# A decoder's second layer in another cyclic order, with one block of products per tile and three norms and one scaling on ACT

**Profile.** The page is one execution under the profiler, slowest core; times in us unless marked ns, Lnnn a source line. Parts: engine busy times, 40 slices in busy tenths (PEclk is TensorE's granted clock), DMA queues, the critical chain, the costliest instruction groups (busy, mean ns, idle before and its releaser), DMA issues.

```text
span 432.3 us, 7249 instructions
## 1 busy us (share of the span) xinstructions
PE 340.5 (79%) x2292; PEld 243.0 (56%) x2292; DVE 290.3 (67%) x742; ACT 213.3 (49%) x622; POOL 184.5 (43%) x255
## 2 busy tenths in 40 slices
PE   2999999899999937898799938998786778865121
PEld 1888887567665624484689725665554444543000
DVE  3658677467777486758355354457887989776993
ACT  1331332699889612305355202676674657752422
POOL 1400181731344222005777177455646426433772
PEclk9999999999999785899999985799896989867555
DMA  7990000500000060002787422111011000000001
GB/s 243 329 366 4 0 2 8 188 3 2 14 12 14 14 218 14 12 2 97 233 291 218 135 77 83 49 52 50 12 39 36 2 12 1 14 14 0 12 13 37
DMA packets 20213, 31.60 MB, mean 73 GB/s; under 512 B 3920, under 2 KB 12496, under 8 KB 20048
## 3 DMA queue, kind: packets, MB, share of 16 engines
q1 hardware_dynamic: 17104, 22.74, 15.5%
q0 software_dynamic: 3072, 8.39, 6.6%
HBM read 24.84 MB, written 6.29 MB: 72 GB/s over the span
## 4 chain that ended last, share of the span: by engine, by line
PE 58%; DVE 20%; issue 8%; DMA 5%; POOL 5%; ACT 4%; SPq 0%; DVEq 0%; ACTq 0%; POOLq 0%
PE scores L455 8%; PE bank L465 6%; PE scores L241 5%; PE bank L241 5%; PE bank L477 4%; PE bank L253 3%; PE scores L1048 3%; POOL e_x L1311 3%; PE bank L1390 3%; DMA e_x<-h_dram,c_slot 2%; DVE ln_st L162 2%; PE bank L486 2%; DVE x_sb L1299 2%; DVE t_nm L549 2%; PE bank L620 2%
## 5 line engine op out<-in xcount | busy, mean ns | idle before, releaser
L511 ACT ACTIVATE t_pb<-scores,t_nm 128x128 f32<-128x128 f32 x256 | 73.9, 385 | 38.2 <-DVE t_nm L549 38.1
L170 POOL TENSOR_SCALAR ln_ve<-ln_mv 128x1 f32<-128x1 f32 x48 | 13.1, 272 | 125.1 <-DVE ln_mv L164 124.9
L549 DVE TENSOR_REDUCE t_nm<-scores 128x4 f32<-128x512 f32 x64 | 43.8, 686 | 28.2 <-PE scores L455 28.1
L455 PE MATMUL scores<-t_km,t_qT 32*128 32x256 f32 x256 | 47.7, 450 | 0.7 <-ACT t_pb L511 0.5
L1311 POOL DMA_INDIRECT e_x<-h_dram,c_slot x32 | 30.9, 965 | 36.1 <-DVE c_slot L1285 26.6
L465 PE MATMUL bank<-ident,t_pb 128*128 128x128 f32 x256 | 45.1, 305 | 0.9 <-ACT t_pt L518 0.6
L518 ACT COPY t_pt<-bank 128x512 f32<-128x512 f32 x64 | 38.6, 603 | 9.1 <-PE bank L465 9.1
L1325 POOL DMA_INDIRECT w<-ye_dram,c_grow x32 | 32.1, 1004 | 17.3 <-DMA ye_dram<-w 9.6
L465 PEld LDWEIGHTS bank<-ident,t_pb 128*128 128x128 f32 x256 | 33.0, 157 | 10.5 <-issue 5.6
L559 POOL TENSOR_TENSOR t_km<-t_kf,parity 128x256 f32<-128x256 f32 x24 | 15.5, 660 | 39.6 <-PE scores L455 21.7
L172 POOL TENSOR_TENSOR ln_rstd<-ln_ve,half_pow 128x1 f32<-128x1 f32 x48 | 28.7, 599 | 4.0
(11 more groups left out here) (253 smaller groups left out, 770.8 us busy)
## 6 DMA issues: line engine op xcount, KB each, us to landing
ye_dram<-w SPq DMA_DIRECT2D x16, 256.0 KB, 2.9
e_w<-in_we SPq DMA_DIRECT2D x1, 2048.0 KB, 12.5
scratch<-in_we SPq DMA_DIRECT2D x1, 2048.0 KB, 9.1
t_km<-in_we SPq DMA_DIRECT2D x1, 2048.0 KB, 9.7
scratch<-in_we SPq DMA_DIRECT2D x4, 512.0 KB, 5.8
w<-in_w SPq DMA_DIRECT2D x1, 1280.0 KB, 8.3
x_sb<-in_x SPq DMA_DIRECT2D x4, 256.0 KB, 5.3
ctxT<-in_ctxT SPq DMA_DIRECT2D x1, 1024.0 KB, 7.2
```

Of the source, the lines that this page charges most:

```text
L455: mm = pe.matmul(score_banks(n)[:, i], att.qT[rows, b % 2, j // 2, :], att.km[rows, b % 2, j // 2 if b < BATCH else 0, :, :], start=True, ...
L511: act.activation(att.pb[:, n % 2, i, :], score_banks(n)[:, i // 2, i % 2, :], ACT.Exp, bias=att.nm[:, b % 2, h:h + 1]).then_inc(T.P, 1)
L549: v.tensor_reduce(att.nm[:, b % 2, CH * j:CH * (j + 1)].rearrange("p (s h) -> p s h", s=2), score_banks(n), AX.X, ALU.max, negate=True).th ...
```

**Old kernel.**

| what | value |
|---|---|
| median of 3 runs | 435.73 us (433.97 to 435.89) |
| the profiled execution: its time, its span | 434.31 us, 432.3 us |
| busy over the span: PE, DVE, ACT, POOL | 340.5, 290.3, 213.3, 184.5 us |
| chain that ended last: PE, DVE, issue | 58%, 20%, 8% of the span |
| granted TensorE clock, mean | 0.87 of full speed |

**Computes.**

```python
x = x + L0_attn(layernorm(x))           # gated recurrence over the tokens
x = x + L0_xattn(layernorm(x), ctx)     # 16 heads over ctx, int8 fake quantisation
x = x + L0_ffn(layernorm(x))            # 32 experts, top 4, and a shared FFN
x = x + L1_attn(layernorm(x))           # 16 heads, 8 kv heads: softmax(q k^T / 4) v, then wo
x = x + L1_xattn(layernorm(x), ctx)     # WKV recurrence: k = layernorm(x), v = ctx
x = x + L1_ffn(layernorm(x))            # int8 product

# WKV, per batch and channel, over the tokens
no = max(o, u + kt); A = exp(o - no); E = exp(u + kt - no)
y = (A * p + E * vt) / (A * q + E)
no2 = max(w + o, kt); A2 = exp(w + o - no2); E2 = exp(kt - no2)
p, q, o = A2 * p + E2 * vt, A2 * q + E2, no2

# the int8 product
scale = max(max|x|, 1e-7) / 127
q = clip(round(x / scale), -128, 127)
out = (q @ weight.T) * scale * w_scale + bias      # float16
```

**Modification.** The four step functions and the four tails are replaced by one step function per engine, walked over cycles `c` to the last tile's end. A tile's keys, values and query are written by one run of products into three parts of bank 7, one cycle ahead of its scores, and copied out from there. Attention's division comes one cycle after the scores, the output product and the recurrence's input two after, the recurrence's scans three, its quotient and residual four, the quantisation five and the int8 product six. `sum`, `reciprocal`, `numerator`, `quotient` and the two scans are issued separately. The three norms run on ACT as `rstd * x + shift`, and POOL computes `shift = -mean * rstd` in a third small operation beside the two of `rstd`. The scaling of the last quantisation moves from DVE to ACT. `fill` waits for what emptied banks 6 and 7 last.

```diff
+        def pool_rstd_shift(g, n, b):
+            i, (ln, before) = n * BATCH + b, counts(n, b)
+            steps = before + b
+            g.wait_ge(ln.mv, before + 1)
+            g.tensor_scalar(ln_ve[:, i:i + 1], ln_mv[:, i, 1:2], LN_EPS, None, ALU.add).then_inc(ln.ve, 1)
+            g.wait_ge(ln.ve, steps + 1)
+            g.tensor_tensor(ln_rstd[:, i:i + 1], ln_ve[:, i:i + 1], half_pow[:, 0:1], ALU.pow).then_inc(ln.ve, 1)
+            g.wait_ge(ln.ve, steps + 2)
+            g.tensor_scalar(ln_shift[:, i:i + 1], ln_mv[:, i, 0:1], ln_rstd[:, i:i + 1], -1.0,
+                            ALU.mult, ALU.mult).then_inc(ln.rstd, 1)
+        def act_norm(act, n, b, out):
+            i, (ln, before) = n * BATCH + b, counts(n, b)
+            act.wait_ge(ln.rstd, before + 1)
+            act.activation(out, x_sb[:, b, :], ACT.Identity, bias=ln_shift[:, i:i + 1],
+                           scale=ln_rstd[:, i:i + 1]).then_inc(ln.h, 1)
...
+        def pe_d_products(pe, b):
+            n = BATCH + b
+            fill(pe, 7, T.qT, KC * (n + 1))
+            pe.wait_ge(T.hT, n + 1)
+            for at, w in ((0, wk1), (1, wv1)):
+                for k in range(KC):
+                    left, right = (w[:, k, :], att.hT[:, b % 2, k, :]) if at == 0 else (att.hT[:, b % 2, k, :], w[:, k, :])
+                    pe.matmul(bank[7][:, in_products(at)], left, right, start=(k == 0), stop=(k == KC - 1))
+            for c in range(KC):
+                for k in range(KC):
+                    mm = pe.matmul(bank[7][:, D + c * P:D + (c + 1) * P], wq1[:, k, c * P:(c + 1) * P],
+                                   att.hT[:, b % 2, k, :], start=(k == 0), stop=(k == KC - 1))
+            mm.then_inc(T.K, 1)
+        def pe_d_back(pe, b):
+            if b < BATCH - 1:
+                fill(pe, 7, T.o, BATCH + b + 1)
+            else:
+                pe.wait_ge(T.P, 2 * HEADS * BATCH)
+            pe_back(pe, BATCH + b)
...
+        def act_d_norm(act, b):
+            act.wait_ge(T.hTp, BATCH + b - 1)
+            act_norm(act, 3, b, att.h[:, b % 2, :])
+        def act_d_enter(act, b):
+            act.wait_ge(T.hTp, BATCH + b + 1)
+            act.wait_ge(T.K, BATCH + b - 1)
+            act.copy(att.hT[:, b % 2], bank[6][:, 0:D].rearrange("p (k n) -> p k n", k=KC)).then_inc(T.hT, 1)
+        def act_d_keys(act, b):
+            n = BATCH + b
+            act.wait_ge(T.K, n + 1)
+            act.wait_ge(T.km0, n)
+            act.wait_ge(T.km1, BATCH)
+            act.copy(att.kf[:, 0, :], bank[7][:, in_products(0)]).then_inc(T.kf, 1)
+        def act_d_query(act, b):
+            n = BATCH + b
+            act.wait_ge(T.v1, n + 1)
+            act.wait_ge(T.S, GROUPS * (n - 1))
+            act.activation(att.qT[:, b % 2], bank[7][:, in_products(2)].rearrange("p (c n) -> p c n", c=KC),
+                           ACT.Copy, scale=ATT_SCALE).then_inc(T.qT, KC)
...
+        def dve_d_values(v, b):
+            n = BATCH + b
+            v.wait_ge(T.kf, kf_count(n, 0))
+            v.wait_ge(T.O, GROUPS * (n - 2))
+            v.tensor_copy(att.v1[:, n % 3, 0:KV_HEADS, 0:HD],
+                          bank[7][:, in_products(1)].rearrange("p (h d) -> p h d", h=KV_HEADS)).then_inc(T.v1, 1)
...
+        def pe_d_step(pe, c):
+            def of(b, part, *more):
+                if 0 <= b < BATCH:
+                    part(pe, *more, b)
+            def block(part, b, j):
+                if 0 <= b < BATCH:
+                    part(pe, BLOCKS + GROUPS * b + j)
+            block(pe_scores, c, 0)
+            of(c - 6, pe_f_product)
+            block(pe_turn, c - 1, 2)
+            of(c + 1, pe_d_enter)
+            block(pe_values, c - 1, 1)
+            block(pe_scores, c, 1)
+            of(c - 2, pe_d_leave_turn)
+            of(c - 4, pe_e_out)
+            block(pe_values, c - 1, 2)
+            block(pe_turn, c - 1, 3)
+            of(c - 2, pe_d_leave)
+            of(c + 1, pe_d_products)
+            of(c - 5, pe_f_turn)
+            block(pe_values, c - 1, 3)
+            block(pe_scores, c, 2)
+            block(pe_turn, c, 0)
+            block(pe_scores, c, 3)
+            of(c - 1, pe_d_back)
+            block(pe_turn, c, 1)
+            of(c - 2, pe_e_in)
+            block(pe_values, c, 0)
+        def act_d_step(act, c):
+            def of(b, part, *more):
+                if 0 <= b < BATCH:
+                    part(act, *more, b)
+            def block(part, b, j):
+                if 0 <= b < BATCH:
+                    part(act, BLOCKS + GROUPS * b + j)
+            block(act_exp, c, 0)
+            block(act_turned, c - 1, 3)
+            of(c - 5, act_f_whole)
+            of(c - 3, act_e_ratio)
+            block(act_exp, c, 1)
+            of(c + 1, act_d_keys)
+            if 0 <= c - 1 < BATCH:
+                act_back(act, BATCH + c - 1)
+            of(c + 1, act_d_query)
+            block(act_turned, c, 0)
+            of(c - 2, act_e_norm)
+            of(c - 5, act_f)
+            block(act_exp, c, 2)
+            of(c - 2, act_e_keys)
+            of(c - 4, act_f_norm)
+            block(act_turned, c, 1)
+            if c - 5 < BATCH - 1:
+                of(c - 5, act_f_out)
+            of(c + 2, act_d_norm)
+            block(act_exp, c, 3)
+            of(c + 2, act_d_enter)
+            block(act_turned, c, 2)
+            of(c - 2, act_e_relus)
+            of(c - 1, act_d_leave)
+            of(c - 2, act_e_states)
+        def dve_d_step(v, c):
+            def of(b, part, *more):
+                if 0 <= b < BATCH:
+                    part(v, *more, b)
+            def block(part, b, j):
+                if 0 <= b < BATCH:
+                    part(v, BLOCKS + GROUPS * b + j)
+            block(dve_maximum, c, 0)
+            of(c - 4, dve_e_quotient)
+            of(c - 5, dve_f_in)
+            of(c + 2, dve_d_combined)
+            block(dve_maximum, c, 1)
+            of(c - 4, dve_e_residual)
+            of(c - 3, dve_e_clamp)
+            of(c - 4, dve_e_left)
+            of(c + 2, dve_stats, 3)
+            of(c - 2, dve_d_leave)
+            of(c - 3, dve_e_states)
+            of(c - 2, dve_d_left)
+            of(c - 3, dve_e_products)
+            of(c + 1, dve_d_values)
+            block(dve_maximum, c, 2)
+            of(c + 3, dve_d_combining)
+            block(dve_maximum, c, 3)
+            of(c - 3, dve_e_sum)
+            of(c - 3, dve_e_numerator)
+            of(c - 1, dve_d_attended)
+            of(c - 3, dve_e_reciprocal)
+            of(c - 2, dve_e_maxima)
+        def pool_d_step(g, c):
+            def of(b, part, *more):
+                if 0 <= b < BATCH:
+                    part(g, *more, b)
+            def gather(b, k):
+                if 0 <= b < BATCH:
+                    pool_c_gather(g, b, [k])
+            of(c - 3, pool_e_kv)
+            of(c - 3, pool_e_rv)
+            of(c - 2, pool_rstd_shift, 4)
+            if 0 <= c + 1 < BATCH:
+                key_copies(g, BATCH + c + 1, 0, T.km0)
+            of(c + 2, pool_rstd_shift, 3)
+            gather(c + 4, 0)
+            of(c - 4, pool_rstd_shift, 5)
+            gather(c + 4, 1)
+            if c - 5 < BATCH - 1:
+                of(c - 5, pool_f_residual)
+            gather(c + 4, 3)
+            gather(c + 4, 2)
+        E = sems("e", "hTp kT ov e rel a2 e2 z r kv rv p q num den y yTp res zero")
         take = views(scratch)
         f_h = take([P, 2, D])
...
-        def dve_e_norm(v, e):
+            v.memset(plus_round[:, :], ROUND).then_inc(E.zero, 1)
+            v.wait_ge(E.zero, 10)
+        def act_e_norm(act, e):
             if e >= 2:
-                v.wait_ge(E.hTp, e - 1)
-            norm(v, 4, e, f_h[:, e % 2, :])
+                act.wait_ge(E.hTp, e - 1)
...
@@ -1673,37 +1684,49 @@
             v.wait_ge(E.a2, e + 1)
             v.wait_ge(E.e2, e + 1)
             v.tensor_tensor_scan(flat(f_q), flat(f_a2), flat(f_e2), 0.0, ALU.mult, ALU.add).then_inc(E.q, 1)
+        def dve_e_products(v, e):
             v.wait_ge(E.kv, e + 1)
             v.tensor_tensor_scan(flat(f_p), flat(f_a2), flat(f_kv), 0.0, ALU.mult, ALU.add).then_inc(E.p, 1)
-        def dve_e_reciprocal(v, e):
+        def dve_e_sum(v, e):
             v.wait_ge(E.r, e + 1)
             v.wait_ge(E.q, e + 1)
             v.tensor_tensor(f_den, f_q[:, :, 0:SEQ], f_r, ALU.add).then_inc(E.den, 1)
-            v.wait_ge(E.den, e + 1)
-            v.reciprocal(f_rd, f_den).then_inc(E.rd, 1)
-        def dve_e_quotient(v, e):
+        def dve_e_reciprocal(v, e):
+            v.wait_ge(E.den, 2 * e + 1)
+            v.reciprocal(f_rd, f_den).then_inc(E.den, 1)
+        def dve_e_numerator(v, e):
             v.wait_ge(E.rv, e + 1)
             v.wait_ge(E.p, e + 1)
             if e >= 1:
                 v.wait_ge(E.yTp, e)
             v.tensor_tensor(f_num, f_p[:, :, 0:SEQ], f_rv, ALU.add).then_inc(E.num, 1)
+        def dve_e_quotient(v, e):
             v.wait_ge(E.num, e + 1)
-            v.wait_ge(E.rd, e + 1)
```

(126 more changed lines are left out.)

208 lines of the change are left out of this document (10 added, 198 removed).

**Effect.** Change in run time: -5.9%.

The change takes 410.66 us in the median of four runs (409.29 to 417.09), against 435.81 us before. The ratio is 0.9413, with a 95% interval of 0.9348 to 0.9478. On the chip of the first experiments it took 413.97 us against 436.65 us (ratio 0.9501, 0.9441 to 0.956). The profile shown here as "after" is of that second visit, with a span of 411.6 us, since the first profile is of a run that a lower granted clock made longer (417.09 us, clock 0.872), and such runs stand in the medians and are left out of the ratios.

The account below looks back on a forecast made before the run. The prediction took DVE as nearest to a limit in the second layer, with PE's list tied to it. From 435.7 us it took 8 for DVE's work and 8 for the products, added 2 at the start: 422 us, range 409 to 434.

Parts of the forecast that it names:

- 8 us for the DVE work that goes to ACT: Second layer: scalings and norms leave DVE; 8 us counted as on the path, in the stretches with all stages.
- 13 us of DVE operations and waits: Second layer: scalings 4.1 us, norms 4.0 and 2.6, waits for POOL's reciprocal root 2.3; 8 us counted.
- A busy share of 12.16 in 13 us: Second layer with every stage running: DVE nearest to a limit, against 10.16 us for PE and 8.71 for ACT.
- 8 us for one run of products: PE's list: the values' copy leaves PE's way; 8 of the query products' 18.2 us wait counted as gain.
- the rest of the order: PE's list: the order was said not to free PE's other waits, for maxima and exponentials; no gain counted.
- Seven norms less on POOL: POOL loses seven norms of 1673 ns, 11.7 us, mostly off the path, and gains a small operation per norm.
- The start: First tile: its root stands behind two more gathers on POOL, costing 2 us that nothing covers.
- the two gathers: POOL at the start: two more gathers of 1018 ns ahead of the first tile's root, 2 us.
- The tail was set equal: Last tile's clamp and scans behind an earlier tile's quotient, residual and quantisation: cost equal to DVE's lost norms and scalings.
- The strongest other side: Added cycle costs its whole length in the tail and ACT stalls on POOL's roots: about 442 us; slower's chance 0.11.

Follow-up runs that it names:

- the first experiments: The session timing, on one chip, the unchanged kernel after, its engine moves undone, its products split, and the moves in the old steps; the kernel after took 413.97 us.

**Why the prediction was right in its direction and short in its size.**

The prediction was 422 us with a range of 409 to 434. The time, 410.66 us, lies in the range near its low end: 25.1 us gained where 13.7 were forecast.

**The main cause is the order of the lists, not the work that changed engines.** With the new order and its one run of products kept, the three norms put back on DVE and POOL and the scaling back on DVE, the kernel took 412.3 us, where the full change took 414.0 and the kernel before 436.7 us in the same session. The second layer of the kernel with the order alone holds 12.6 us less idle time of TensorE (57.4 to 44.8 us) and 9.5 us less matmul time for the same 800 matmuls (116.9 to 107.4 us) than the kernel before, at a mean granted clock of 0.79 where it was 0.76. So a part of what the order gained came by TensorE's clock; no run holds the clock fixed, so how much of it is a result of the shorter waits is open.

**The step that failed: 8 us for the DVE work that goes to ACT.** The term came from 13 us of DVE operations and waits, 8 of them taken as being on the path. The runs measure nothing for it. The second layer has 13.5 us less DVE work (127.56 to 114.09 us from 258 us), but ACT has 14.8 us more (94.16 to 108.98). A norm of 128x256 that took DVE 375 to 445 ns takes ACT 604 ns. The Trainium skill, page "ScalarE: Activation LUTs", section "Rules for kernel authors", advises VectorE and not ScalarE for adds and multiplies. The trace agrees for these rows in memory. In the three full cycles DVE was busy 38.8 of 42.5 us with the moves and 40.4 of 43.2 us without them, so the freed time came back as 0.7 us there. A busy share of 12.16 in 13 us was read as DVE being the limit. It was high partly because the old steps put the adding of expert rows, the recurrence and the quantisation of different tiles into the same cycles: the new order holds 5.5 us less of the same DVE work in three of them.

**The step whose size held, but not its wait: 8 us for one run of products.** The forecast read that the query's products wait 18.2 us for DVE's copy of the values, and counted 8. The 18.2 us add up two queues that stand at the same time, 7.6 us of the matmuls and 10.6 us of the weight loads, so 7.6 us was all that TensorE's matmuls stood there. With the three products again made one after another in one part of the bank, each waiting for a copy, the kernel took 421.4 us, 7.4 us more than with the single run. But in that kernel the matmuls stood 5.0 us for ACT's copy of the keys, and 0.4 us for DVE's of the values. And in the old steps, taking 5.8 of the 7.6 us away, with one norm moved up as well, gained 2 to 3 us. So that 8 lies near 7.4 us is luck in part: no run shows 8 us for the wait that was named.

**The step that was left out: the rest of the order.** The prediction said that the order frees PE of no other wait, those for maxima and exponentials among them. ACT's waits for maxima fell from 29.4 to 0.6 us, and DVE's for scores from 19.2 to 9.0 us. TensorE's idle time in the second layer fell from 57.4 to 41.8 us, of which its wait for the values' copy was 7.6. Of the 22.7 us gained on that chip, 7.4 are the run of products, and some 15 this. Inside it the runs show the following:
- In the new order the scores must lead the turns by two blocks of heads. With a lead of one, and ACT's list (but not DVE's and POOL's) fitted to it, the kernel took 459.7 us, and PE stood 30.3 us for ACT's copies.
- The place of the reciprocal between the maxima is worth nothing: 411.6 us.
- Removing the values' copy from PE's way in the old steps, and moving one norm up, gave 2 to 3 us of 436.5. The wait of PE for that copy fell from 5.3 to 0.2 us in the stretch of the fullest cycles, and others replaced it.
- The three fullest cycles fell from 54.7 to 42.5 us, about half of it less DVE work in them, 7.2 us, and half less idle time of DVE, 5.1 us. TensorE is busy 4.0 us less in them (41.5 to 37.5 us).

What stays open is how the 15 us split between the lead, the spreading of DVE's work over the cycles, and TensorE's clock, which rose with both. The longer lead was not tried in the old steps.

**POOL.** Seven norms less on POOL were called mostly off the path, and they are: with eight of them back at 1494 ns the kernel was no slower. A norm on POOL has company, though. In the kernel before, POOL's norm at 341.55 us took 1.24 us, and of the two row additions of DVE beside it the first 0.75 and the second 0.49 us, where their mean is 0.51 us. The Trainium skill, page "SBUF — State Buffer", section "SBUF: two separate sides", has it that a DVE operation with two inputs in memory and a GpSimd operation that reads memory lock each other out for a whole instruction. This pair does not show such a lock: the norm ran from 341.55 to 342.79 us and the additions from 341.63 to 342.90 us, side by side, and only the first addition took some 0.24 us more than the mean. No run here isolates it.

**The start and the tail.** The start was to cost 2 us: the first scores begin 0.9 us later (265.8 to 266.7 us). With the norms back on DVE and POOL, and the same gathers ahead of the root, they begin at 264.5 us, so the two gathers did not cost 2 us. The tail was set equal: from the last scores to the end it fell from 51.5 to 48.6 us. With the norms back it is 50.9 us, so the moves are worth some 2 us in the tail, where DVE is still the busiest engine (34.9 of 48.6 us), and lose 1.5 us ahead of it (first to last scores 96.3 us with them, 94.8 us without).

**The strongest other side,** that the added cycle and ACT in each norm's chain make it 442 us, did not come: the tail, with the added cycle in it, is 2.9 us shorter. That a cycle is as long as what is left to do in it is my reading of this, and no run tests it. The norms on ACT did cost that much in other lists, though. With the norms on ACT in the old steps, behind the exponentials, the kernel took 459.7 us. PE's entrance to the recurrence waited 12.1 us in the stretch where it had waited 7.8 for DVE, which is the smaller part: of 24.2 us between the spans, 16.5 were longer matmuls at a mean granted clock of 0.67 in the second layer, where it had been 0.76. Why the clock stayed low is not shown.

**What to carry to other kernels.**

In a kernel of in-order engines, first ask in which order each engine meets the others, and only then which engine does an operation: moving 24 norms and eight scalings gained nothing in a fitting order, and cost 23 us in an unfitting one. Try issuing the matmuls whose results start a round trip (scores, maximum, exponential) one block further ahead: here the new order did not work without it. Let products that share an input write separate parts of a bank, so that no copy stands between them. A busy share near one over a few cycles may be the fault of how stages coincide: look at the same work per cycle under another staging before paying to move it. Read a wait per queue before counting it: a sum over the matmuls and the weight loads can count the same time twice. And when two orders of the same matmuls differ, compare TensorE's busy time and granted clock beside its waits, since between 5 and 20 us of the differences here are matmuls that took longer or shorter.

**What was not expected.**

- Reordering PE's list by one block, with ACT's list fitted to it and the same instructions, moved the time from 414 to 459.7 us, twice the whole gain of the change (in two sessions, in which the kernel before took 436.65 and 435.67 us).
- The 800 matmuls of the second layer kept TensorE busy 107.4 us with the order alone and 133.3 us with the moves alone, at mean granted clocks of 0.79 and 0.67.
- Taking a 5.3 us wait of PE out of three cycles of 54.7 us left them at 54.8 us.
- The same norm of 128x256 took 411 to 446 ns on DVE, 604 ns on ACT and 1494 ns on POOL.
